# Adaptive-norm attention block: load order and job order of the first stage

### What is the reference?

```python
mod = (_silu(L0_c) @ L0_wmod).reshape(1, 6, 1, -1)             #
sa, ca, ga, sb, cb, gb = (mod[:, k] for k in range(6))         #
ga = (2 * (ga >= 0) - 1) * jnp.maximum(jnp.abs(ga), 0.25)      #
gb = (2 * (gb >= 0) - 1) * jnp.maximum(jnp.abs(gb), 0.25)      #
h = _layernorm(x, axis=-1) * (1 + ca) + sa                     #
norm_q = rmsnorm(h @ W_cq, q_scale)                            #
norm_kv = rmsnorm(h @ W_ckv, kv_scale)                         #
k_rope = h @ W_krope         # rotated                         #
q_nope = norm_q @ W_dq_nope; k_nope = norm_kv @ W_dk_nope
# scores use q_nope . k_nope = norm_q (W_dq_nope W_dk_nope^T) norm_kv^T;
# the kernel forms that product of weights per head            #
attn = softmax(causal(scores)); x = x + ga * (attn @ value @ W_o)
x = x + gb * ffn(_layernorm(x) * (1 + cb) + sb)
```

### What does the change do?

Queues: SyncE now issues quarter 0 of x first, then the two halves of `w_mod`, then quarters 1 to 3. The identity and the condition go first on ScalarE's queue, with a semaphore of their own (`s_first`), and mask and scales behind them. GpSimd issues the input weights (`wx`, `wkr`) ahead of the head weights. TensorE's jobs begin with `xT` of quarter 0, `mod`, `xT` of quarter 1; `wqT`, `wkT` and both `A` jobs follow. VectorE and ScalarE take their steps in the matching order, and the bounding of the gates moves behind `wq_lo`.

```diff
-        jobs = [("wqT", k) for k in range(4)] + [("wkT", k) for k in range(2)]
-        jobs += [("mod", 0)]
-        for c in range(2):
-            jobs += [("xT", c, f) for f in range(DF)] + [("A", c)]
+        jobs = [("xT", 0, f) for f in range(DF)] + [("mod", 0)] + [("xT", 1, f) for f in range(DF)]
+        jobs += [("wqT", k) for k in range(4)] + [("wkT", k) for k in range(2)] + [("A", k) for k in range(2)]
         for c in range(2, NC):
             jobs += [("z", c - 2, k) for k in range(2)] + [("xT", c, f) for f in range(DF)]
...
+        s_first = sem("s_first")
...
         @block.sync
         def _(sp):
-            sp.dma_start(ident[:, :], ident_in).then_inc(s_small, 16)
-            sp.dma_start(mk32[:, :], mask_in).then_inc(s_small, 16)
-            sp.dma_start(qs[:, :], q_scale.rearrange("(p a) -> p a", a=1)).then_inc(s_small, 16)
-            for r in (0, KVR):
-                sp.dma_start(kvs[r:r + KVR, :], kv_scale.rearrange("(p a) -> p a", a=1)).then_inc(s_small, 16)
-            for k in range(2):
-                sp.dma_start(cs[:, k:k + 1], cond[0, k * P:(k + 1) * P].rearrange("(p a) -> p a", a=1)).then_inc(s_small, 16)
+            xv = x.rearrange("a (t p) d -> p (a t) d", p=P)
+
+            def load_x(c):
+                sp.dma_start(xs[:, c * TPC:(c + 1) * TPC, :], xv[:, c * TPC:(c + 1) * TPC, :]).then_inc(s_x[c], 16)
+
+            load_x(0)
             for k in range(2):
                 sp.dma_start(wm[k], w_mod[k * P:(k + 1) * P, :]).then_inc(s_wm, 16)
-            xv = x.rearrange("a (t p) d -> p (a t) d", p=P)
-            for c in range(NC):
-                sp.dma_start(xs[:, c * TPC:(c + 1) * TPC, :], xv[:, c * TPC:(c + 1) * TPC, :]).then_inc(s_x[c], 16)
+            for c in range(1, NC):
+                load_x(c)
...
         @block.gpsimd
         def _(pool):
+            pool.dma_start(wx[:, :, 0:QR], w_cq.rearrange("(k p) n -> p k n", p=P)).then_inc(s_wx, 16)
+            pool.dma_start(wx[:, :, QR:QR + KVR], w_ckv.rearrange("(k p) n -> p k n", p=P)).then_inc(s_wx, 16)
+            pool.dma_start(wkr[:, :, :], w_kr.rearrange("(k p) n -> p k n", p=P)).then_inc(s_wx, 16)
             pool.dma_start(wkn[:, :, :], w_kn.rearrange("r (h n) -> r h n", h=NH)).then_inc(s_wqk, 16)
             pool.dma_start(wqn[:, :, :], w_qn.rearrange("r (h n) -> r h n", h=NH)).then_inc(s_wqk, 16)
             pool.dma_start(wqr[:, :, :, :], w_qr.rearrange("r (h i e) -> r h i e", h=NH, e=2)).then_inc(s_wqk, 16)
-            pool.dma_start(wx[:, :, 0:QR], w_cq.rearrange("(k p) n -> p k n", p=P)).then_inc(s_wx, 16)
...
         @block.vector
...
-            dve.wait_ge(s_small, 16 * 7)
+            dve.wait_ge(s_first, 16 * 3)
             did(dve.tensor_copy(identb[:, :], ident[:, :]))
...
+            def absorbed_weights():
+                dve.wait_ge(s_small, 16 * 4)
+                did(dve.tensor_copy(maskb[:, :], mk32[:, :]), consts_ready)
+                did(dve.tensor_scalar(qs[:, :], qs[:, :], SCORE_SCALE, None, ALU.mult))
+                dve.wait_ge(s_wqk, 48)
+                did(dve.tensor_scalar(wkn[:, :, :], wkn[:, :, :], kvs[0:KVR, 0:1], None, ALU.mult), wkn_ready)
...
             statistics(0)
+            norm(0)
+            input_weights()
             statistics(1)
-            norm(0)
+            norm(1)
             statistics(2)
-            norm(1)
-            input_weights()
+            statistics(3)
 
             job_done(dve, ("mod", 0))
             free(dve.tensor_copy(mod[:, :], bank(("mod", 0))[:, 0:12]), ("mod", 0))
             taken(dve, ("mod", 0))
...
             for base in (2, 8):
-                did(dve.tensor_scalar(mod[:, base:base + 2], mod[:, base:base + 2], 1.0, None, ALU.add))
-            own()
-            did(dve.tensor_tensor(gates, sign, size, ALU.mult), mod_ready)
-            statistics(3)
+                did(dve.tensor_scalar(mod[:, base:base + 2], mod[:, base:base + 2], 1.0, None, ALU.add), mod_ready)
             norm(2)
+            absorbed_weights()
             norm(3)
+
+            def gates_bounded():
...
             split(0)
+            split(1)
             absorbed(0)
-            split(1)
             absorbed(1)
...
             did(dve.tensor_tensor(wq_lo[:, 0:NH, :], wqa[:, :, :], wq_hi[:, 0:NH, :].bitcast(F32), ALU.subtract))
+            gates_bounded()
             split(2)
...
         @block.scalar
         def _(act):
-            act.wait_ge(s_small, 16 * 7)
+            act.dma_start(ident[:, :], ident_in).then_inc(s_first, 16)
+            for k in range(2):
+                act.dma_start(cs[:, k:k + 1], cond[0, k * P:(k + 1) * P].rearrange("(p a) -> p a", a=1)).then_inc(s_first, 16)
+            act.dma_start(mk32[:, :], mask_in).then_inc(s_small, 16)
+            act.dma_start(qs[:, :], q_scale.rearrange("(p a) -> p a", a=1)).then_inc(s_small, 16)
+            for r in (0, KVR):
+                act.dma_start(kvs[r:r + KVR, :], kv_scale.rearrange("(p a) -> p a", a=1)).then_inc(s_small, 16)
+            act.wait_ge(s_first, 16 * 3)
             act.activation(sc[:, :], cs[:, :], ACT.Silu).then_inc(silu_ready, 1)
-            for k in range(4):
-                job_done(act, ("wqT", k))
...
-            act.wait_ge(mod_ready, 1)
+            act.wait_ge(mod_ready, 2)
+
+            def weights_turned():
+                for k in range(4):
+                    job_done(act, ("wqT", k))
...
             modulate(0)
             modulate(1)
+            weights_turned()
             for k in range(2):
                 taken(act, ("A", k))
             act.wait_ge(wqa_ready, 2)
...
         @block.tensor
         def _(pe):
-            pe.wait_ge(s_small, 16 * 7)
+            pe.wait_ge(s_first, 16 * 3)
```

More of the change, by code:

```diff
@@ L332, in _ @@
             pool.dma_start(wqr[:, :, :, :], w_qr.rearrange("r (h i e) -> r h i e", h=NH, e=2)).then_inc(s_wqk, 16)
-            pool.dma_start(wx[:, :, 0:QR], w_cq.rearrange("(k p) n -> p k n", p=P)).then_inc(s_wx, 16)
-            pool.dma_start(wx[:, :, QR:QR + KVR], w_ckv.rearrange("(k p) n -> p k n", p=P)).then_inc(s_wx, 16)
-            pool.dma_start(wkr[:, :, :], w_kr.rearrange("(k p) n -> p k n", p=P)).then_inc(s_wx, 16)
             pool.dma_start(ck[:, :, :], cos_k.rearrange("(t p) i -> p t i", p=P)).then_inc(s_tab, 16)
@@ L413, in _ @@
             taken(dve, ("mod", 0))
[L414 to L417, removed]
-            own()
[L419 to L422, removed]
             for base in (2, 8):
-                did(dve.tensor_scalar(mod[:, base:base + 2], mod[:, base:base + 2], 1.0, None, ALU.add))
-            own()
-            did(dve.tensor_tensor(gates, sign, size, ALU.mult), mod_ready)
-            statistics(3)
+                did(dve.tensor_scalar(mod[:, base:base + 2], mod[:, base:base + 2], 1.0, None, ALU.add), mod_ready)
             norm(2)
+            absorbed_weights()
             norm(3)
+            def gates_bounded():
+                gates = mod[:, :].rearrange("p (s k f) -> p s k f", s=2, k=3)[:, :, 2, :]
+                sign, size = gt[:, :, 0:2], gt[:, :, 2:4]
+                did(dve.tensor_scalar(sign, gates, 0.0, 2.0, ALU.is_ge, ALU.mult))
+                did(dve.tensor_scalar(size, gates, -1.0, None, ALU.mult))
+                own()
+                did(dve.tensor_scalar(sign, sign, -1.0, None, ALU.add))
+                did(dve.tensor_tensor(size, gates, size, ALU.max))
+                own()
+                did(dve.tensor_scalar(size, size, 0.25, None, ALU.max))
+                own()
+                did(dve.tensor_tensor(gates, sign, size, ALU.mult))
             def split(c):
@@ L510, in _ @@
         def _(act):
-            act.wait_ge(s_small, 16 * 7)
-            act.activation(sc[:, :], cs[:, :], ACT.Silu).then_inc(silu_ready, 1)
-            for k in range(4):
-                job_done(act, ("wqT", k))
[L515 to L520, removed]
+            act.dma_start(ident[:, :], ident_in).then_inc(s_first, 16)
[6 more added lines that the diff above has]
+            act.wait_ge(s_first, 16 * 3)
+            act.activation(sc[:, :], cs[:, :], ACT.Silu).then_inc(silu_ready, 1)
             for c in range(NC):
@@ L524, in _ @@
                 act.activation(sd[:, cols], mv[:, cols, 1], ACT.Sqrt, bias=eps[:, 0:1]).then_inc(sd_ready, 1)
-            act.wait_ge(mod_ready, 1)
+            act.wait_ge(mod_ready, 2)
+            def weights_turned():
+                for k in range(4):
+                    job_done(act, ("wqT", k))
+                    free(act.activation(wqT[:, 4 * k:4 * k + 4, :].rearrange("p h n -> p (h n)"),
+                                        bank(("wqT", k))[:, :], ACT.Copy), ("wqT", k))
+                for k in range(2):
+                    job_done(act, ("wkT", k))
+                    free(act.activation(wkT[:, 8 * k:8 * k + 8, :].rearrange("p h n -> p (h n)"),
+                                        bank(("wkT", k))[:, :], ACT.Copy), ("wkT", k))
             def modulate(c):
```

### What did one profiled run look like?

The page is one execution under the profiler, slowest core; times in us unless marked ns, Lnnn a source line. Parts: engine busy times, 40 slices in busy tenths (PEclk is TensorE's granted clock), DMA queues, the critical chain, the costliest instruction groups (busy, mean ns, idle before and its releaser), DMA issues. The chain is left out here.

```text
span 1268.1 us, 23091 instructions
## 1 busy us (share of the span) xinstructions
PE 1183.7 (93%) x6874; PEld 876.5 (69%) x6874; DVE 938.7 (74%) x1979; ACT 858.2 (68%) x2208; POOL 588.6 (46%) x511
## 2 busy tenths in 40 slices
PE   5849999999999999999999999999999998499997
PEld 5737676767676767676767676767676766387786
DVE  4888786868686868686868686868777777566664
ACT  2638686868686868686868686868777777254221
POOL 2537464646565656555646474646565540100000
PEclk8879999999999999999999999999999999799999
DMA  9220010100000000000010101010101010560000
GB/s 261 67 70 1 2 33 12 21 17 17 17 17 17 17 17 17 17 17 17 17 25 8 33 0 33 0 33 0 33 0 33 0 34 1 147 218 1 18 17 33
DMA packets 23163, 42.37 MB, mean 33 GB/s; under 512 B 5921, under 2 KB 15777, under 8 KB 20705
## 3 DMA queue, kind: packets, MB, share of 16 engines
q1 hardware_dynamic: 22496, 39.16, 11.5%
q0 software_dynamic: 640, 2.88, 0.8%
HBM read 31.42 MB, written 10.62 MB: 33 GB/s over the span
## 5 line engine op out<-in xcount | busy, mean ns | idle before, releaser
L924 ACT ACTIVATE prob<-scores,nm 128x512 f32<-128x512 f32 (+3 forms) x640 | 397.3, 630 | 37.4 <-DVE nm L857 27.6
L854 DVE TENSOR_REDUCE mx<-scores 128x1 f32<-128x512 f32 (+2 forms) x576 | 346.4, 615 | 52.5 <-PE scores L796 51.3
L818 PE MATMUL work<-ident,prob 128*128 128x128 f32 x2176 | 331.1, 275 | 19.0 <-DVE oraw L868 12.0
L818 PEld LDWEIGHTS work<-ident,prob 128*128 128x128 f32 x2176 | 250.5, 141 | 90.0 <-issue 31.8
L792 PE MATMUL scores<-k_hi,q_hi 128*128 128x512 f32 (+3 forms) x640 | 274.5, 429 | 6.2 <-DVE q_lo L752 6.2
L938 ACT ACTIVATE pt1hi<-work 128x512 f16<-128x512 f32 (+3 forms) x384 | 208.1, 548 | 99.9 <-PE work L818 98.5
L796 PE MATMUL scores<-k_hi,q_lo 128*128 128x512 f32 (+3 forms) x640 | 253.7, 396 | 0.0
L862 DVE SCALAR_TENSOR_TENSOR pt1lo<-work,pt1hi 128x512 f16<-128x512 f32 (+3 forms) x384 | 231.4, 617 | 14.9 <-ACT pt1hi L938 14.6
L793 PE MATMUL scores<-k_lo,q_hi 128*128 128x512 f32 (+3 forms) x640 | 234.1, 366 | 0.0
L740 POOL TENSOR_TENSOR yc<-y,cosr 64x512 f32<-64x512 f32 x60 | 76.9, 1282 | 335.7 <-ACT y L947 335.7
L862 DVE SCALAR_TENSOR_TENSOR pt0lo<-work,pt0hi 128x512 f16<-128x512 f32 (+3 forms) x256 | 143.7, 582 | 80.7 <-ACT pt0hi L938 80.7
(11 more groups left out here) (210 smaller groups left out, 1659.6 us busy)
## 6 DMA issues: line engine op xcount, KB each, us to landing
cosr<-rl_scratch SPq DMA_DIRECT2D x16, 512.0 KB, 4.7
ot_scratch<-sinr SPq DMA_DIRECT2D x16, 512.0 KB, 4.2
ot<-ot_scratch SPq DMA_DIRECT2D x16, 512.0 KB, 8.8
xs<-in_L_attn_x_dram SPq DMA_DIRECT2D x4, 512.0 KB, 14.7
xn<-in_L_attn_W_o_dram SPq DMA_DIRECT2D x1, 2048.0 KB, 8.3
x<-in_L_attn_x_dram SPq DMA_DIRECT2D x1, 2048.0 KB, 12.7
out_dram<-res SPq DMA_DIRECT2D x4, 512.0 KB, 2.9
z<-in_L_attn_W_dq_nope_dram POOLq DMA_DIRECT2D x1, 1024.0 KB, 7.2
```

Of the source, the lines that this page charges most:

```text
L818: ins = pe.transpose(wbank[BANK[("t", v)]][:, k * P:(k + 1) * P], prob[:, v % SBANKS, k * P:(k + 1) * P], ident[:, :])
L854: dve.tensor_reduce(mx[:, i, k:k + 1], b, AX_X, ALU.max).then_inc(unit_max, 1)
L924: act.activation(prob[:, v % SBANKS, 0:n], sbank[v % SBANKS][:, 0:n], ACT.Exp, bias=nm[:, i:i + 1], accum_out=lsum[:, i, k:k + 1]).then_in ...
```

### How fast was the old version?

| what | us |
|---|---|
| time, median of 3 runs | 1274.09 (1271.69 to 1274.36) |
| the profiled execution: its own time | 1269.91 |
| the profiled execution: span | 1268.1 |
| TensorE busy | 1183.7 (93%) |
| VectorE busy | 938.7 (74%) |
| ScalarE busy | 858.2 (68%) |
| GpSimd busy | 588.6 (46%) |
| first TensorE matmul | 14.69 after the start |
| last VectorE step of `prepare` | starts at 76.97 |
| first matmul of `attend` | 77.98 |

### What happened to the run time?

The edit cost 0.61% of the run time.

The changed kernel took 1280.84 us (median of 5, 1277.99 to 1281.08) against 1271.69 us (1270.84 to 1274.36) for the kernel before in the same session: ratio 1.0061, 95% interval 1.0043 to 1.0078. It is slower, by 9.15 us in the medians. The ratio is estimated from all executions and can differ from the quotient of the medians; its interval stands for a loss of 5.5 to 9.9 us. The profiled execution took 1281.08 us with a span of 1279.2 us, 11.1 us over the span of before.

The account below looks back on a forecast made before the run. The first stage's chain from loads to wq_hi was taken as the bound: 25.5 + 5.3 + 3.3 + 5 = 39.1 us, plus 2.2 us scaling, wq_hi near 41.3 us as before. Forecast 1272.8 us, range 1268.5 to 1276.5.

Parts of the forecast that it names:

- What bounds the stage: First stage, ending near 78 us: a chain of loads, modulation, job A, then wqa and its rounding to wq_hi sets the pace.
- The modulation can start near 25.5 us: ScalarE, first stage: after the loads and VectorE's statistics and norms, modulation starts about 7.5 us sooner than before.
- w_mod's landing near 16.5 us: Loads: w_mod stands behind x's 512 KB on the same queue, whose first transfer is some 4 us earlier.
- quarters 1 to 3 near 18 to 22 us: Loads: landing times put on the later quarters of x, after which VectorE's statistics and norms follow.
- 6.5 us of VectorE work behind it: VectorE after quarters 1 to 3 land: about 6.5 us of statistics and norms, including 1.4 us for four statistics.
- The series behind it (5.3 and 3.3 us): Behind the modulation's start, now in series: two modulated quarters, 5.3 us, and six copies of turned weights, 3.3 us.
- Both `A` jobs, 6.0 or 4 us, taken as 5: TensorE's head-weight products behind the copies: 6.0 us as before, perhaps 4 us at full clock; 5 in the sum.
- the scaling: Between the A jobs and wq_hi: 2.2 us, from 39.1 us to wq_hi's start near 41.3 us.
- The bounding of the gates adds 0.9 us: VectorE's list: the bounding, now behind wq_lo, adds about 0.9 us.
- A lean to a small gain: Whole kernel: loads landing 2 to 3 us sooner than assumed would gain that much; chance of over 0.2% faster 0.33.
- The way to the other side: TensorE turns weights at low clock just before A and w_mod lands no earlier: 1277 us; chance of slower 0.17.

### Why was the prediction wrong?

**The main cause.** The kernel became slower because the change puts the product of the head weights (job `A`) at the end of a series on ScalarE: modulate two quarters (5.3 us), then copy the turned weights (3.1 us). That series began only 2.0 us sooner than before (31.31 against 33.30 us), where before the weights were copied by 20.2 us, in time in which ScalarE had nothing else. TensorE sat idle for 4.1 us behind it, its clock fell to 1.2 GHz, and `A` took 6.7 us. So `A` ended at 46.6 us instead of 36.9 us, and the attention began 8.8 us later, of the 11.1 us by which the profiled execution was longer. Two kernels show it. With the weights turned and copied between the two quarters, `A` started at 37.4 us, took 3.8 us, and the kernel was 3.8 us over before instead of 9.15 us (1273.83 to 1277.20 us, against 1277.99 to 1281.08 us for the changed kernel). With 32 useless transposes on TensorE in the idle stretch, and no other edit, `A` took 3.75 us from the same start and the kernel was 4.2 us over before (1275.48 to 1276.85 us). The two gains, 5.4 and 4.9 us, overlap, as both hold the 2.9 us by which `A` ran faster. At the attention's first matmul, where the changed kernel is 8.8 us late, the transposes alone returned 3.7 us: that is the price of the low clock in and behind `A`. The new place of the weights returned 5.7 us, as it shortens the series and the gap at once.

**What bounds the stage: right.** The prediction followed the chain from the loads over the modulation and `A` to the rounding of the scaled weights (`wq_hi`) as the mark. `wq_hi` moved by 7.2 us and the start of the attention by 8.8 us; the kernel with the transposes moved them back by 3.2 and 3.7 us.

**The modulation can start near 25.5 us: wrong, and the step that failed.** It started at 31.31 us, 5.8 us later than said, so that 2.0 us instead of 7.8 us were there to pay for the series behind it. The prediction put w_mod's landing near 16.5 us (it was 13.9 us) and quarters 1 to 3 near 18 to 22 us; its sum has the first of them at 19.0 us. Quarter 1 landed at 23.7 us, which is 4.7 of the 5.8 us. The 6.5 us of VectorE work behind it was about right (7.1 us, and 0.4 us more to ScalarE's start). With the condition on a semaphore of its own, the modulation product on TensorE ended 5 us sooner and the vectors were copied at 30.99 us all the same, and the kernel took 1280.76 us. So the late quarter and VectorE's steps behind it, not w_mod and not the product, set that start. Those steps hold the statistics of quarters 2 and 3, ahead of the copy; no run moved the copy ahead of them, and none brought quarter 1 forward, so how much either would give is not shown. The bytes in front of quarter 1 were counted as if the queue's earlier start moved all of them up; what moved up was quarter 0 and w_mod, while the statistics of quarter 1 started at 23.74 us against 22.30 us before.

The Trainium skill, DMA: Bandwidth & Descriptors, section on queues, rings and completion order, says that a DMA engine takes packets from its queues in turn. In the trace the two 0.5 KB transfers of the condition, on a queue with little else, took 7.8 and 12.6 us and had landed by 14.45 us, while quarter 1 of x, issued 0.5 us behind them on the queue with w_mod, landed at 23.7 us. That fits, but no run here isolates it.

**The series behind it (5.3 and 3.3 us): right.** 5.3 and 3.1 us.

**Both `A` jobs, 6.0 or 4 us, taken as 5: mis-sized.** They took 6.67 us. The prediction left the clock open and took the middle. It had in its own sum that TensorE would have nothing to do while ScalarE finished, and did not use it. Behind 4.1 us of idle the granted clock was 0.5; behind 0.7 us of idle, and behind the transposes, it was 1.0. Together: 31.3 + 5.3 + 3.3 + 6.7 + 1.7 = 48.3 us, as measured, against 41.3 us predicted; the two misses, 5.8 and 1.7 us, less 0.5 us on the scaling, are the whole 7.0 us.

The Trainium skill, TensorE: Matmul & The Clock Gate, section on what is actually happening, has 1.2 GHz for an idle array and 2.4 GHz for one that has been busy. By that rule the transposes help, and the trace agrees: `A` took 3.75 us at a granted 1.0 instead of 6.67 us at 0.5. The kernel before does not fit it, and there the measurement decides: its granted clock was 0.50 from 22 to 34 us with TensorE busy throughout.

**The bounding of the gates adds 0.9 us: wrong both ways.** Behind `wq_lo` it took 2.35 us, and moved into an idle stretch it gave nothing back (1280.98 us). The step behind it waited for ScalarE instead.

**A lean to a small gain: wrong.** It rested on loads that might land 2 to 3 us sooner; quarter 1 landed later than assumed. The way to the other side was named with 1277 us, w_mod no earlier than before and the low clock in the turned weights. w_mod did land earlier (13.9 against 19.1 us); the low clock was the right kind of cause at the wrong jobs. The turned weights ran quickly after the first few (2.6 and 1.2 us for the two sets); `A`, behind the idle stretch, did not.

**What stays open.** With the weights between the quarters 3.8 us are left. `wq_hi` is there 1.8 us later than before, and from it to the attention's first matmul it is 38.3 us against 36.9 us before. No run isolates that 1.4 us. The loads and the order were also tried apart: the order alone cost 14.8 us, the loads alone 8.3 us, since the loads bring head weights and scales late for an order that begins with them. That the loads partly pay for the order is measured; how much of the remaining 3.8 us is theirs is not.

### What carries over to other kernels?

Bringing an input forward pays only from the transfer on which the next serial engine waits; here the statistics of quarter 0 came 6 us sooner and those of quarter 1, which counted, 1.4 us later. Before moving work behind another step, ask whether it used time in which its engine was idle: the copies of the weights were free at 16 to 20 us and cost 3.1 us in line at 36.6 us. And where a move opens a gap of some microseconds on TensorE, price the matmuls behind the gap at half the clock, or put something into the gap: here `A` took 6.7 to 7.1 us behind gaps of 3.4 to 4.1 us, and 3.8 us behind one of 0.7 us or one filled with transposes. A list without a gap is no promise of the full clock, though: in the kernel before, the first half of `A` ran at a granted 0.50 in the midst of busy time.

### What did the runs show of the hardware?

The granted clock in the profile's windows and the matmuls' own durations do not always agree. In the changed kernel the windows from 20 to 30 us say 1.00, and yet all 24 matmuls of the modulation product from `wm` take 352 ns, the time that most of them took in the kernel before, where the granted clock was 0.50. There the quickest took 249 ns. Before first, then after (durations min/median/max in ns), then one of those windows of the kernel after:

```profile
L613 PE MATMUL prep<-sc,wm x24: 249/352/353, 19.8 to 27.4; 128*128 128x1 f32 x24
```

```profile
L628 PE MATMUL prep<-sc,wm x24: 352/352/352, 20.5 to 30.1; 128*128 128x1 f32 x24
```

```profile
24.00:26.00 2.00, 2.00 (x11) 1.00 1.31 349
```

The kernel with the condition's own semaphore shows it for `A`: 7.06 us, in a window that says 1.00. With the gates bounded in VectorE's idle stretch it took the same 7.06 us, at a granted 0.50.

```profile
40.02 7.06 PE L640 MATMUL prep<-wdi,z 128*128 128x64 f32 x32 [3.67 <-ACT wdi L540]
```

```profile
40.00:44.00 4.00, 3.98 (x19) 1.00 0.01 4
```

So in these traces the duration of like matmuls is the surer sign. The Trainium skill, TensorE: Matmul & The Clock Gate, section on seeing it yourself, warns that clock events in traces have been seen to be unreliable on trn2; these rows agree.

The stretch from the attention's first matmul to the end of the span runs the same code in all eight traces, and yet it took 1190.0 to 1190.5 us in four of them (the kernel before, the new job order with the old loads, the condition's own semaphore, the transposes) and 1191.6 to 1192.4 us in the other four. In those four the ninth exponential of the softmax came 8.8 to 9.1 us behind the first, in three of the shorter ones 7.9 to 8.0 us, but in the fourth, the new job order with the old loads, 9.3 us. The changed kernel is among the longer. Its windows show the low clock 17 us behind the attention's first matmul:

```profile
104.00:106.00 2.00, 2.00 (x8) 0.50 0.00 0
106.00:108.00 2.00, 2.00 (x10) 0.50 0.00 0
108.00:110.00 2.00, 2.00 (x14) 0.85 0.00 0
```

This stretch holds the last 2.3 us of the 11.1 us of span (1192.4 against 1190.1 us). When the clock rises against the kernel's stages may decide it; no run here sets that apart. Each kernel has one trace, and five executions of the changed kernel alone lay between 1277.99 and 1281.08 us, so the 2.3 us may be the spread of executions and no cost of the change. In the same way 1.9 us of what the kernel with the transposes gained in its trace lie in this stretch (1190.5 against 1192.4 us).
